# Layer norm of a graph network, moved into the second half of each layer's sums

### What does this kernel compute?

```python
edge_index = jnp.stack([src, dst])
x = _layernorm(x + _L0_gnn_ref(x, edge_index, L0_gnn_W, L0_gnn_b), axis=-1)
x = _layernorm(x + _L1_gnn_ref(x, src, dst, ...), axis=-1)      # attention (softmax over a node's edges)
x = _layernorm(x + _L2_gnn_ref(x, L2_gnn_weight, src, dst, edge_type_16), axis=-1)
x = _layernorm(x + _L3_gnn_ref(x, ..., src, dst, edge_type_200, 50000), axis=-1)

def _layernorm(x, axis=-1, eps=1e-05):
    m = jnp.mean(x, axis=axis, keepdims=True)
    v = jnp.var(x, axis=axis, keepdims=True)
    return (x - m) / jnp.sqrt(v + eps)
```

### What was edited?

`norm_phase` is gone. `norm_parts` makes the same chain per chunk (square, reduce, root, reciprocal, scale, store), and each stage that sums takes its parts into its own engines' programs. Chunk c is squared once `added` has reached `ready(c)`: (14c + 13 + 391) // 8 + 1 windows, which is 51 for the first chunk and 98 for the last. VectorE does `variance` after the add of window `ready(c)` and `invert` one window later; GpSimd scales every chunk (VectorE scales none) five windows later, all capped at the last window. In layer 0 the buffer of squares is a piece of `got`, one chunk deep, and ScalarE waits first until that stage's messages have left it; elsewhere it is three deep. The end of the stage waits for all stores.

```diff
--- before.py
+++ after.py
@@ -879,7 +879,7 @@
         mm.then_inc(reduced, 1)
 
 
-    def remaining(sp=None, pe=None, dve=None, reg=None, since=PAIRS):
+    def remaining(sp=None, pe=None, dve=None, reg=None, since=PAIRS, norm=None):
         if dve:
             hots(dve, since)
         for w in range(since, WINDOWS):
@@ -891,16 +891,123 @@
                 if w + 1 < WINDOWS:
                     hots(dve, w + 1)
                 add(dve, reg, w)
+                norm.vector(dve, w)
 
     def begin(pe):
         rouse(pe, n, rows_of(sums[0]), AWAKE)
 
     r.begin = begin
+    r.added = added
     r.load, r.weigh, r.hots, r.add, r.steps, r.stir, r.remaining = load, weigh, hots, add, steps, stir, remaining
     return r
 
 
-def sum_phase(nc, n, rows, name):
+def norm_parts(nc, n, to, scale, rows, sb, sem, sq=None):
+
+    r = Net()
+    SQ, KEPT = 1 if sq is not None else 3, 8
+    a = n.acc[:, 0:TILES, :].rearrange("p (g c) d -> p g c d", c=J)
+    if sq is None:
+        sq = sb("sq", [P, SQ, J, D])
+    var = sb("var", [P, KEPT, J])
+    dev = sb("dev", [P, KEPT, J])
+    inv = sb("inv", [P, KEPT, J])
+    eps = sb("eps", [P, 1])
+
+    eps_set = sem("eps_set")
+    var_step = sem("var_step")
+    inv_step = sem("inv_step")
+    squared = sem("squared")
+    var_made = sem("var_made")
+    dev_made = sem("dev_made")
+    inv_made = sem("inv_made")
+    rows_made = sem("rows_made")
+    rows_out = sem("rows_out")
+
+    by_part = lambda t, c: tiles_of(t, c * J, J)
+    flat = lambda t: t.rearrange("p c d -> p (c d)")
+    spread = lambda t: t.unsqueeze(2).broadcast_to([P, J, D])
+    whole = N_NODES // P
+    full = whole // J
+    ready = lambda c: (J * c + J - 1 + TILES - 1) // WIN + 1
+
+    def variance(dve, c):
+        dve.wait_ge(squared, c + 1)
+        if c >= KEPT:
+            dve.wait_ge(dev_made, c - KEPT + 1)
+        ins = nc.vector.tensor_reduce(var[:, c % KEPT], sq[:, c % SQ], AX_X, ALU.add)
+        if scale is not None:
+            linker(dve, var_step, c)(ins)
+            ins = nc.vector.tensor_tensor(var[:, c % KEPT], var[:, c % KEPT], n.inv_deg[:, c * J:(c + 1) * J], ALU.mult)
+        ins.then_inc(var_made, 1)
+
+    def invert(dve, c):
+        dve.wait_ge(dev_made, c + 1)
+        if c >= KEPT:
+            dve.wait_ge(rows_made, c - KEPT + 1)
+        ins = nc.vector.reciprocal(inv[:, c % KEPT], dev[:, c % KEPT])
+        if scale is not None:
+            linker(dve, inv_step, c)(ins)
+            ins = nc.vector.tensor_tensor(inv[:, c % KEPT], inv[:, c % KEPT], scale[:, c * J:(c + 1) * J], ALU.mult)
+        ins.then_inc(inv_made, 1)
+
+    def normalise(pool, c):
+        pool.wait_ge(inv_made, c + 1)
+        nc.gpsimd.tensor_tensor(a[:, c], a[:, c], spread(inv[:, c % KEPT]), ALU.mult).then_inc(rows_made, 1)
+
+    def square(act, c, added):
+        act.wait_ge(added, ready(c))
+        if c >= SQ:
+            act.wait_ge(var_made, c - SQ + 1)
+        nc.scalar.activation(sq[:, c % SQ], a[:, c], ACT.Square).then_inc(squared, 1)
+
+    def root(act, c):
+        act.wait_ge(var_made, c + 1)
+        if c >= KEPT:
+            act.wait_ge(inv_made, c - KEPT + 1)
+        nc.scalar.activation(dev[:, c % KEPT], var[:, c % KEPT], ACT.Sqrt, bias=eps[:, 0:1], scale=1.0 / D).then_inc(dev_made, 1)
+
+    def store(act, c):
+        act.wait_ge(rows_made, c + 1)
+        if rows == PAD:
+            act.dma_start(by_part(to, c), flat(a[:, c])).then_inc(rows_out, 16)
+            return
+
+        tiles = J if c < full else whole - full * J
+        first = c * J * P
+        with nc.allow_non_contiguous_dma(reason="rows of 256 bytes"):
+            act.dma_start(to[first:first + tiles * P, :].rearrange("(t p) d -> p t d", p=P),
+                          a[:, c, 0:tiles, :]).then_inc(rows_out, 16)
+            if c == full:
+                left = N_NODES - whole * P
+                act.dma_start(to[whole * P:N_NODES, :], a[0:left, c, tiles, :]).then_inc(rows_out, 16)
+
+    def begin(dve):
+        nc.vector.memset(eps[:], EPS).then_inc(eps_set, 1)
+
+    def vector(dve, w):
+        for c in range(NCH):
+            if min(ready(c), WINDOWS - 1) == w:
+                variance(dve, c)
+        for c in range(NCH):
+            if min(ready(c) + 1, WINDOWS - 1) == w:
+                invert(dve, c)
+
+    def scalar(act, added):
+        act.wait_ge(eps_set, 1)
+        in_turn([(lambda c: square(act, c, added), 0), (lambda c: root(act, c), 0), (lambda c: store(act, c), 3)], NCH)
+        act.wait_ge(rows_out, 16 * (NCH if rows == PAD else NCH + 1))
+
+    def gpsimd(pool, w):
+        for c in range(NCH):
+            if min(ready(c) + 5, WINDOWS - 1) == w:
+                normalise(pool, c)
+
+    r.begin, r.vector, r.scalar, r.gpsimd = begin, vector, scalar, gpsimd
+    return r
+
+
+def sum_phase(nc, n, rows, to, scale, name):
 
     DEEP = 4
     ctx, sb, ps, sem = phase(nc, name)
@@ -909,6 +1016,8 @@
         reduce = reduce_parts(nc, n, n.rel_every, name, sb, ps, sem)
         sort = sort_parts(nc, n, SRC, n.sorted_src, sb, ps, sem, False)
         got = sb("got", [P, DEEP, G, D])
+        spare = got[:].rearrange("p m c d -> p (m c d)")[:, 0:J * D].rearrange("p (s c d) -> p s c d", s=1, d=D)
+        norm = norm_parts(nc, n, to, scale, PAD, sb, sem, spare)
 
         gathered = [sem(f"gathered{m}") for m in range(DEEP)]
         msgs_out = [sem(f"msgs_out{m}") for m in range(DEEP)]
@@ -950,6 +1059,8 @@
 
             in_turn([(gather, 0)] + by_group(sort.gpsimd(pool, pool.to_reg(PAD + 1))))
             sort.finish(pool)
+            for w in range(WINDOWS):
+                norm.gpsimd(pool, w)
 
         @block.tensor
         def _(pe):
@@ -961,13 +1072,17 @@
         @block.scalar
         def _(act):
             in_turn(by_group(sort.scalar(act)))
+            for m in range(DEEP):
+                act.wait_ge(msgs_out[m], 16 * len(range(m, NG, DEEP)))
+            norm.scalar(act, reduce.added)
 
         @block.vector
         def _(dve):
             first = dve.alloc_register(f"{name}_first_dve")
+            norm.begin(dve)
             in_turn(by_group(sort.vector(dve)) + [(pairs(lambda w: reduce.hots(dve, w)), 3),
                                                   (pairs(lambda w: reduce.add(dve, first, w)), 5)])
-            reduce.remaining(dve=dve, reg=first)
+            reduce.remaining(dve=dve, reg=first, norm=norm)
 
 
 def gat_phase(nc, n, rows, name):
@@ -1238,12 +1353,13 @@
             dve.wait_ge(pads_set, 1)
 
 
-def rel_phase(nc, n, rows, name):
+def rel_phase(nc, n, rows, to, name):
 
     GOT, H = 4, 4
     ctx, sb, ps, sem = phase(nc, name)
     with ctx:
         reduce = reduce_parts(nc, n, n.rel_every, name, sb, ps, sem)
+        norm = norm_parts(nc, n, to, None, PAD, sb, sem)
         kind = sb("kind", [P, TILES])
         past = sb("past", [P, H, TILES])
         high = sb("high", [P, TILES, H])
@@ -1715,12 +1835,13 @@
             link(nc.vector.tensor_copy(n.alpha[:, 0:TILES], back_p[:]))
 
 
-def weighted_phase(nc, n, name):
+def weighted_phase(nc, n, to, rows, name):
 
     ctx, sb, ps, sem = phase(nc, name)
     with ctx:
         weighed = sem("weighed")
         reduce = reduce_parts(nc, n, n.rel_every, name, sb, ps, sem, weighed)
+        norm = norm_parts(nc, n, to, None, rows, sb, sem)
         block = ctx.enter_context(nc.Block())
 
         @block.sync
@@ -1731,7 +1852,7 @@
         @block.gpsimd
         def _(pool):
             first = pool.alloc_register(f"{name}_first_pool")
-            in_turn([(lambda w: reduce.weigh(pool, first, w), 0)], WINDOWS)
+            in_turn([(lambda w: reduce.weigh(pool, first, w), 0), (lambda w: norm.gpsimd(pool, w), 0)], WINDOWS)
 
         @block.tensor
         def _(pe):
@@ -1742,7 +1863,13 @@
         @block.vector
         def _(dve):
             first = dve.alloc_register(f"{name}_first_dve")
-            in_turn([(lambda w: reduce.hots(dve, w), 0), (lambda w: reduce.add(dve, first, w), 1)], WINDOWS)
+            norm.begin(dve)
+            in_turn([(lambda w: reduce.hots(dve, w), 0), (lambda w: reduce.add(dve, first, w), 1),
+                     (lambda w: norm.vector(dve, w), 1)], WINDOWS)
+
+        @block.scalar
+        def _(act):
+            norm.scalar(act, reduce.added)
 
 
 def order_parts(nc, n, k, sb, ps, sem):
@@ -2094,119 +2221,6 @@
-def norm_phase(nc, n, to, scale, rows, name):
...
 def build(nc, x, edge_fields, w, out):
@@ -2282,19 +2296,15 @@
                 prepare_phase(nc, n)
                 sort_phase(nc, n)
                 order_and_merge(nc, n, DST, "dst")
-                sum_phase(nc, n, n.y, "edges0")
-            norm_phase(nc, n, n.x1, n.inv, PAD, "norm0")
+                sum_phase(nc, n, n.y, n.x1, n.inv, "edges0")
         gat_phase(nc, n, n.x1, "edges1")
         run_softmax_phase(nc, n, None, "runs1")
-        weighted_phase(nc, n, "sums1")
-        norm_phase(nc, n, n.x2, None, PAD, "norm1")
-        rel_phase(nc, n, n.x2, "edges2")
```

(6 more changed lines are left out.)

### What does the profiler show before the change?

The page is one execution under the profiler, slowest core; times in us unless marked ns, Lnnn a source line. Parts: engine busy times, 40 slices in busy tenths (PEclk is TensorE's granted clock), DMA queues, the critical chain, the costliest instruction groups (busy, mean ns, idle before and its releaser), DMA issues. The chain is left out here.

```text
span 4816.2 us, 78959 instructions
## 1 busy us (share of the span) xinstructions
PE 3842.5 (80%) x24401; PEld 2966.1 (62%) x24401; DVE 3256.5 (68%) x7334; ACT 950.0 (20%) x1960; POOL 2518.1 (52%) x2257
## 2 busy tenths in 40 slices
PE   6796666666666838999996994999986499996993
PEld 5695455555555737666665773888875266664773
DVE  8897555555555575566666776888866577334776
ACT  6563111111111020233330003111102011110002
POOL 0000677777777131477771337777712377771334
PEclk9898767776766978999997997999998555555997
DMA  5132111111111235544431333222223345441335
GB/s 137 51 108 82 34 38 36 38 37 39 36 38 36 79 137 162 151 115 113 118 96 44 89 86 128 69 68 70 68 79 127 96 112 111 110 110 44 90 88 137
DMA packets 433199, 410.59 MB, mean 85 GB/s; under 512 B 218189, under 2 KB 305791, under 8 KB 432823
## 3 DMA queue, kind: packets, MB, share of 16 engines
q1 hardware_dynamic: 307542, 302.07, 21.9%
q0 software_dynamic: 62720, 52.31, 6.5%
q10 hardware_dynamic: 62560, 51.34, 3.2%
HBM read 286.27 MB, written 132.02 MB: 87 GB/s over the span
## 5 line engine op out<-in xcount | busy, mean ns | idle before, releaser
L1065 POOL DMA_INDIRECT edges_got<-x,cols_dst x392 | 436.9, 1115 | 276.8 <-PE edges_turned L1105 154.7
L1299 POOL DMA_INDIRECT edges_got<-x,cols_dst x392 | 446.5, 1139 | 123.4 <-issue 119.3
L746 POOL DMA_INDIRECT sorted_src<-edges_moved,edges_place x392 | 441.4, 1126 | 124.2 <-issue 123.9
L1464 POOL DMA_INDIRECT edges_got<-x,cols_src x392 | 409.9, 1046 | 177.8 <-issue 102.1
L835 POOL TENSOR_TENSOR sums_win<-sums_win,alpha 128x512 f32<-128x512 f32 x196 | 219.5, 1121 | 525.2 <-DMA sums_win<-msgs 525.1
L946 POOL DMA_INDIRECT edges_got<-y,cols_dst x392 | 399.8, 1020 | 155.4 <-issue 155.4
L653 DVE CUSTOM_DVE_ANT_0 edges_picked<-edges_found,edges_lo_hot 128x256 bf16<-128x256 f32 x392 | 165.1, 421 | 436.1 <-DMA sorted_src<-edges_moved,edges_place 428.8
L876 PEld LDWEIGHTS edges_sums<-edges_win,edges_step_hot 128*128 128x128 f32 x3136 | 386.8, 194 | 28.9 <-issue 6.2
L876 PEld LDWEIGHTS sums_sums<-sums_win,sums_step_hot 128*128 128x128 f32 x3136 | 380.4, 192 | 29.1
L876 PE MATMUL edges_sums<-edges_win,edges_step_hot 128*128 x3136 | 377.0, 274 | 5.1 <-DVE edges_step_hot L842 2.6
L2207 POOL TENSOR_TENSOR acc<-acc,norm_inv 128x896 f32<-128x896 f32 x76 | 153.5, 2033 | 422.3 <-DVE norm_inv L2156 245.3
(11 more groups left out here) (380 smaller groups left out, 7994.2 us busy)
## 6 DMA issues: line engine op xcount, KB each, us to landing
edges_win<-msgs SPq DMA_DIRECT2D x196, 256.0 KB
edges_keys<-step_keys SPq DMA_DIRECT2D x196, 256.0 KB, 3.6
sums_win<-msgs SPq DMA_DIRECT2D x196, 256.0 KB
x<-acc ACTq DMA_DIRECT2D x84, 448.0 KB
msgs<-edges_outs SPq DMA_DIRECT2D x294, 128.0 KB, 2.2
edges_near<-x SPq DMA_DIRECT2D x98, 256.0 KB, 3.6
prepare_xin<-xpad SPq DMA_DIRECT2D x98, 128.0 KB, 2.0
y<-prepare_yw SPq DMA_DIRECT2D x98, 128.0 KB, 1.7
```

The costliest lines, as they stand in the source:

```text
L746: pool.indirect_dma_start(out=table, out_offset=bass.IndirectOffsetOnAxis(ap=place[:, s, c:c + 1], axis=0), in_=moved[:, s, c, :], in_offs ...
L1065: pool.indirect_dma_start(out=got[:, m, c, 0:D], out_offset=None, in_=rows, in_offset=bass.IndirectOffsetOnAxis(ap=n.cols_dst[:, g, 0, c:c ...
L1299: pool.indirect_dma_start(out=got[:, m, c, :], out_offset=None, in_=rows, in_offset=bass.IndirectOffsetOnAxis(ap=n.cols_dst[:, g, 0, c:c + ...
L1464: pool.indirect_dma_start(out=got[:, g % GOT, c, :], out_offset=None, in_=rows, in_offset=bass.IndirectOffsetOnAxis(ap=n.cols_src[:, g, c: ...
```

### How fast was the old version?

| what | value |
| --- | --- |
| median of three runs | 4829.86 us |
| the profiled execution | 4817.93 us, span 4816.2 us, mean granted clock 0.817 |
| busy, share of the span: PE, VectorE, ScalarE, GpSimd | 80%, 68%, 20%, 52% |
| granted clock in the last sums before each norm stage (four stretches of 135 to 146 us) | 1.00 |
| relation sums (3560 to 3690 us): one-hot L842, add L852, mean | 1218 ns, 688 ns |
| norm of layer 0: product with inv_deg L2149, reciprocal L2156, product with inv L2159, mean | 458, 229, 217 ns |
| norm of layer 0: square L2176, root L2182, mean | 948, 306 ns |
| one scaling of a chunk on VectorE (L2165) and on GpSimd (L2207), median over all | 1028, 1687 ns |
| from GpSimd's last scaling of layer 2's norm (3740.64 + 4.05 us) to the next stage's first work | 3748.05 us |

### What did the forecast say?

TensorE sets a window of about 2.9 us, and VectorE becomes the limit of the second halves. 4830 - 188 + 115 = 4757, taken as 4765 us, range 4675 to 4860.

### Did it help?

Change in run time: -3.4%.

The kernel after the change took 4640.67 us (median of four runs, 4635.48 to 4657.45), the one before it 4814.65 us (median of four, 4793.56 to 4834.78). The ratio is put at 0.9656, 95% interval 0.9622 to 0.969: 3.4% or about 166 us faster (the two medians alone differ by 174 us).

What follows compares the result with a forecast made beforehand.

Steps and rivals of the forecast that it cites:

- What comes free: Four norm stages after the sums: 248 us with TensorE idle, less 60 us still exposed, about 188 us saved.
- 15 us of tail a layer: After each layer's last add: the last chunks' norm work, a store and some 6 us of barrier stay exposed.
- What the windows give back: Last 48 windows of each layer: VectorE's need above 2.9 us a window costs 36 + 36 + 12 + 31 = 115 us.
- VectorE's need in a window: Second halves of the sums: 3.65 us in weighted windows, 3.15 in relation windows, 3.55 in the first layer.
- two small products: First layer's windows: two extra VectorE products, 0.46 + 0.22 us a chunk.
- The 0.5 us: Last 48 windows: GpSimd's scaling, 1.2 us a window, should stretch VectorE's work by about another 0.5 us.
- VectorE becomes the limit: Second halves of the sums: VectorE, needing 3.15 to 3.65 us a window against 2.9, sets the pace.
- The way to the other side: Last 48 windows: TensorE waits, its clock about halves, 480 us instead of 115, about 5120 us; slower by over 1%: 0.15.

### Why the gain was two and a half times the forecast

**The main cause.** The kernel gained 3.4%, about 166 us (medians 4814.65 and 4640.67 us, ratio 0.9656), where the forecast had 65 us. The gain comes from the four norms, during which TensorE had been idle: they now run under sums that TensorE paces. From the last add to the next stage's work the four layers took 241 us before and 55 us after. With everything else of the change kept and only the overlap undone, each chunk held back until the last window, the kernel took 4818.28 us beside 4803.95 us for the kernel before. What else the change does brings no gain of its own.

**What comes free: right.** The forecast took 248 us of norm stages less 15 us of tail a layer, 188 us. The traces show 186 us, with tails of 10.6 to 15.4 us. Two small errors cancel here: the stages took 241 us from the last add on, and the tails 55 us instead of 60.

**What the windows give back: the step that failed.** The forecast had 115 us, the traces show 34 us (the last 48 windows of the four layers, 574 us before, 608 us after). What was mis-sized is VectorE's need in a window. Its busy time, divided by 48 windows, grew by:

| layer | forecast | measured | window, before -> after |
| --- | --- | --- | --- |
| 0 | 1.64 us | 0.83 us | 2.98 -> 3.02 us |
| 1 | 1.27 us | 0.54 us | 3.00 -> 3.38 us |
| 2 | 1.24 us | 0.68 us | 2.98 -> 3.00 us |
| 3 | 1.27 us | 0.55 us | 3.00 -> 3.27 us |

The forecast's need was 0.75 us for the reduce and the reciprocal, 0.39 us in layer 0 for two small products, and 0.5 us for the stretching of the one-hot (VectorE's comparison that makes a window's matrices) by GpSimd's scaling of a chunk. The first held: 0.68 us in layer 2, where nothing else was added. The small products took 0.17 and 0.32 us, not 0.46 and 0.22. The 0.5 us didn't come: in layers 0 and 2 the one-hot kept 1.22 and 1.28 us, and in layers 1 and 3 its mean stayed where it was. The window itself was also put at 2.9 us, and took 2.98 to 3.00 us before. Without the 0.5 us, and all else as forecast, the windows give back some 29 us: 11 us in each of layers 1 and 3, 7 us in layer 0, nothing in layer 2.

**Why the 0.5 us didn't come.** It had been carried over from the weighted layers, where the one-hot takes 1.69 instead of 1.22 us beside GpSimd's weighing, as if each microsecond of GpSimd's work cost VectorE a fixed part. But the two operations take turns as wholes, and who pays is decided by who begins first. In layers 0 and 2 GpSimd is released by the reciprocal, or in layer 0 by the product behind it, and the next one-hot begins ahead of it, by 0.16 us in the timeline of layer 2; the scaling took 2.5 us instead of 1.69, on an engine with time to spare. With a 0.5 us reduction put between reciprocal and one-hot, so that GpSimd began first, the one-hot took 1.91 us, the scaling 1.69 us, and the kernel 4772 us; with the same reduction ahead of the reciprocal the one-hot took 1.22 us, the scaling 2.52 us, and the kernel 4690 us. The kernel before could have told it: in its norm stages VectorE's own scalings kept 1.03 to 1.09 us while GpSimd's took 1.69 us or, behind one of VectorE's, 2.40 to 2.47 us; the forecast used the mean of the two, 2.06 us.

The Trainium skill states the same: "Issue order, not op shape, decides who blocks" (SBUF — State Buffer, section Who interferes with whom), with an exclusive hold on the pair of ports that VectorE and GpSimd share and no such wait for a reduction. By that rule the traces agree: one-hot and scaling block each other for whole operations, and the reduce stayed at 1.08 us beside a running scaling.

In the weighted layers 1 and 3 a scaling does sometimes begin first (one-hots up to 2.75 us), and there it costs: without it their windows took 147 and 150 us, with it 162 and 157 us, so 22 of the 31 us that these two layers lost. Not a mean need but single late one-hots made that time: TensorE waited up to 1.29 us for one, and in layer 1 some windows behind such waits ran at half the clock (16 products in 3.52 us instead of 1.89 us), so that TensorE's own busy time rose from 137.3 to 145.9 us for the same work. The mean of layer 1's one-hot, 1.69 us before, was 1.64 us with the scaling and 1.42 us with the scaling left out. That the reduce moves it away from the weighing is the likely reason for the last number, and is not shown.

**VectorE becomes the limit: wrong.** In layer 2 the window stayed at 3.0 us, set by TensorE at a granted clock of 1.00; VectorE was busy 119 of 144 us. In layers 1 and 3, whose windows did grow, it was busy 134 of 162 and 137 of 157 us.

**From 4765 to 4641 us.** Of these 124 us the windows make 81. The forecast started from a median of three runs, 4829.86 us, which a fourth run brought to 4814.65 us: 15 us. Rounding its sum of 4757 us up made 8, and stages that the change doesn't touch another 8. Some 14 us are the difference between the two medians (174 us) and the two profiled executions (160.5 us), and the ends gave 2 us less. With 34 in place of 115 us the forecast's sum is 4676 us.

**The way to the other side was real, and near.** The forecast's rival had TensorE wait for VectorE and lose its clock. In the change the granted clock was 1.00, 0.95, 1.00 and 0.98 in the last 48 windows of the four layers. With the 0.5 us reduction behind the reciprocal it fell to 0.60 in layers 0 and 2, and their windows took 212 and 209 us instead of 145 and 144; the rival had priced 120 us a layer, these two lost 67 and 65 us. With the reduction ahead of the reciprocal, 0.3 us of VectorE's time a window and no stretching, it fell to 0.89 and 0.82 there. In layers 1 and 3 of both kernels it stayed at 0.99 or 1.00, with single waits of TensorE of up to 1.13 us. So the rival's cause, that TensorE waits for VectorE, fits the falls, but what makes the clock fall in one layer and not in another is not shown.

### What carries over to other kernels?

Work that only other engines do can be nearly free beneath a stage that TensorE paces, while the engine that feeds TensorE keeps some idle time and is never much late: here 33 to 40 us of added VectorE work in a 143 us stretch cost 1 to 2 us in layers 0 and 2. An average share doesn't tell that: in layer 1 VectorE had 28 us of idle time in its 162 us, and single late one-hots cost all the same. When two engines block each other by turns, don't price the overlap as a share; look in the program for what releases each of them, and let the engine that isn't near the path begin second. Check then how far the pace-setting engine is from waiting, since a lower clock can take more than the wait itself: behind one wait of 1.14 us, with the reduction ahead of the reciprocal, TensorE ran at 0.50 for over 50 us. And look at the single durations behind a mean before using it; two separate values, as 1.69 and 2.4 us here, are a sign that two engines take turns.

### What did the runs show of the hardware that was not expected?

- A TENSOR_TENSOR on VectorE with both inputs in SBUF (the one-hot's comparison, a scaling) and a multiplication on GpSimd didn't share, they queued: 1.22 and 2.54 us, or 1.69 and 2.66 us, by who began first. Even GpSimd's 128x64 multiplication, 0.29 us alone, took up to 1.2 us behind a one-hot in layers 0 and 2. The adds, which read one input from PSUM, stayed at 0.68 us, and the reductions at 1.08 us.
- A mean of an operation in one stage can hold waits of that stage: the 128x14 product L2149 read 0.46 us in the norm stage (0.17 to 0.77 us, one by one) and its successor 0.17 us in the windows.
- With one-hots of 1.9 us in the mean TensorE waited 1.51 us once in layer 0, its granted clock fell to 0.50 (1.2 GHz), and it ran most of the last 48 windows so; the mean was 0.60, and TensorE was busy 204 of 212 us, by the lower clock and not by more work (936 multiplications, 934 in the change).
